# Attention in a transformer block: the seventh and eighth key tile of a unit join the third pair in the softmax sums

**Profile.** The page is one execution under the profiler, slowest core; times in us unless marked ns, Lnnn a source line. Parts: engine busy times, 40 slices in busy tenths (PEclk is TensorE's granted clock), DMA queues, the critical chain, the costliest instruction groups (busy, mean ns, idle before and its releaser), DMA issues. The chain is left out here.

```text
span 2864.6 us, 76638 instructions
## 1 busy us (share of the span) xinstructions
PE 2707.6 (95%) x27921; PEld 1223.7 (43%) x27921; DVE 1846.6 (64%) x3152; ACT 1640.1 (57%) x2595; POOL 1619.7 (57%) x843
## 2 busy tenths in 40 slices
PE   5888879999999999999999999999689999999999
PEld 4333423443454443444444454444334444444444
DVE  6767548888887888878888878888532332233221
ACT  2233304888888888878888888888531233123312
POOL 1556733888887887877888878878621012101210
PEclk9998977999999999999999999999889999999999
DMA  5554441002002002011020020020111011101100
GB/s 218 163 167 135 147 113 45 26 23 54 27 18 61 20 25 56 25 32 42 26 54 25 20 63 20 22 60 17 44 40 45 1 45 45 45 0 45 45 15 15
DMA packets 120226, 149.50 MB, mean 52 GB/s; under 512 B 20369, under 2 KB 85009, under 8 KB 118845
## 3 DMA queue, kind: packets, MB, share of 16 engines
q1 hardware_dynamic: 119006, 143.74, 16.7%
q10 hardware_dynamic: 868, 0.86, 0.1%
HBM read 101.54 MB, written 42.75 MB: 50 GB/s over the span
## 5 line engine op out<-in xcount | busy, mean ns | idle before, releaser
L1093 DVE TENSOR_REDUCE block_max<-max_ps 128x1 f32<-128x512 f32 x2128 | 1345.7, 684 | 271.3 <-PE max_ps L1150 260.7
L1068 ACT ACTIVATE probs<-st_ps,sc 128x512 f32<-128x512 f32 x2048 | 1269.2, 685 | 337.6 <-PE st_ps L1190 332.1
L1005 POOL TENSOR_TENSOR psum<-probs 128x1024 f32<-128x1024 f32 x512 | 1206.8, 2378 | 368.6 <-PE l_ps L1216 368.6
L1150 PE MATMUL max_ps<-kst,qst 97*32 97x512 f16 x8512 | 872.0, 389 | 20.2 <-DMA kst<-mask_add 19.8
L1190 PE MATMUL st_ps<-qst,kst 99*32 99x512 f16 x8192 | 826.2, 380 | 14.9 <-issue 10.6
L1205 PE MATMUL o_ps<-probs,vst 128*32 128x512 f32 x4112 | 538.4, 592 | 0.0
L1150 PEld LDWEIGHTS max_ps<-kst,qst 97*32 97x32 f16 x8512 | 256.4, 97 | 433.3 <-DVE block_max L1093 259.0
L1190 PEld LDWEIGHTS st_ps<-qst,kst 99*32 99x32 f16 x8192 | 246.0, 96 | 365.3 <-ACT probs L1068 142.7
L1385 PE MATMUL u_ps<-hC,w 128*128 128x512 f16 x1536 | 333.5, 379 | 1.8 <-ACT hC L1471 0.7
L1395 PE MATMUL y_ps<-w,gh 128*128 128x512 f16 x1536 | 334.0, 379 | 0.0
L1517 POOL TENSOR_TENSOR hC<-hfC,hC 128x512 f16<-128x512 f32 x32 | 36.0, 1157 | 476.8 <-ACT hC L1471 476.8
(11 more groups left out here) (114 smaller groups left out, 1504.2 us busy)
## 6 DMA issues: line engine op xcount, KB each, us to landing
raw<-in_L_cond_ff_w SPq DMA_DIRECT2D x16, 1024.0 KB, 7.2
kst<-k_hi SPq DMA_DIRECT2D x18, 512.0 KB
vst<-v SPq DMA_DIRECT2D x9, 1024.0 KB, 11.4
qst<-q_hi SPq DMA_DIRECT2D x68, 128.0 KB, 2.8
inv_sum<-inverses SPq DMA_DIRECT2D x132, 64.0 KB, 2.0
xs<-in_x SPq DMA_DIRECT2D x8, 1024.0 KB, 7.7
v<-vt SPq DMA_DIRECT2D x8, 1024.0 KB, 5.0
xsC<-in_x SPq DMA_DIRECT2D x8, 1024.0 KB, 8.3
```

Of the source, the lines that this page charges most:

```text
L1005: pool.tensor_tensor(psum2[:, j % 2, heads, :], probs[:, k % NSLOT, heads, :], probs[:, (k + 1) % NSLOT, heads, :], ALU.add).then_inc(sums ...
L1068: act.activation(probs[:, kt % NSLOT, hd, :], st_ps[:, n % RING, :], ACT.Exp, scale=keep["sc"][:, C_ALPHA:C_ALPHA + 1]).then_inc(probs_rea ...
L1093: dve.reduce_max(block_max[:, par, j // NQ, j % NQ:j % NQ + 1], max_ps[:, slot, :], AX.X).then_inc(max_used, 1)
L1150: mm = pe.matmul(max_ps[c:c + HD, use % RING, :], qst[0:rows, u % NSLOT, hd, qt * P + c:qt * P + c + HD], kst[0:rows, u // NQ % 2, hd, kc ...
```

**Starting point.**

| | before |
|---|---|
| median of 3 runs | 2863.96 us (2862.93 to 2868.14) |
| the profiled execution: its time, its span | 2866.45 us, 2864.6 us |
| PE, DVE, ACT, POOL busy in the whole span | 2707.6, 1846.6, 1640.1, 1619.7 us |
| from 900 to 1400 us, in attention: PE, DVE, ACT, POOL busy | 495.74, 416.98, 414.98, 404.48 us |
| the same stretch: POOL's adds waited for the matmuls of the sums (L1216) | 97.7 us, 81 times |
| the same stretch: mean of one add of a pair for two heads (L1005) | 2376 ns |

**Computes.**

```python
# B, S, H, NH = 2, 2048, 512, 16;  HD = 32;  float32
h = ada_norm(x, cond, ...)
q, k, v = heads(h @ wq + bq), heads(h @ wk + bk), heads(h @ wv + bv)
q, k = rotary(q), rotary(k)
scores = einsum('bhqd,bhkd->bhqk', q, k) / sqrt(HD)     # masked
attn = softmax(scores, axis=-1)
out = einsum('bhqk,bhkd->bhqd', attn, v)
x = x + out @ wo + bo
return x + gelu(ada_norm(x, cond, ...) @ ff_w1 + ff_b1) @ ff_w2 + ff_b2
```

**Patch.** Within a unit, the pair with index 3 (`LONG`, the seventh and eighth key tile) no longer gets a slot of `psum2` of its own. Its two key tiles are added one after the other, in place, to the slot that holds pair 2. That makes 18 adds on GpSimd per unit where there were 16, and seven groups of matmuls for the sums where there were eight: the one for pair 2 alone, two pairs after it, is left out, and the one two pairs after pair 3 reads both. The semaphores count accordingly, and ScalarE waits for each of the two single tiles before it writes their slots of `probs` again.

```diff
+        LONG = 3
+        GROUPS = PAIRS - 1
+        ADDS = 2 * PAIRS + 2
+        def added(kt, half):
+            j = kt // 2
+            return 2 * j + half + 1 + (2 * (kt % 2) if j == LONG else 2 if j > LONG else 0)
+        def group_of(j):
+            return j if j < LONG else j - 1
+        def slot_of(u, j):
+            return (GROUPS * u + group_of(j)) % 2
...
-                def add_pair(unit, j):
+                def add_pair(unit, u, j):
...
-                        pool.wait_ge(sums_used, PAIRS * unit + j - 1)
+                        pool.wait_ge(sums_used, GROUPS * unit + group_of(j) - 1)
...
+                def add_to_group(unit, u, j):
+                    for kt in (2 * j, 2 * j + 1):
+                        for hp in range(2):
+                            heads = slice(2 * hp, 2 * hp + 2)
+                            total = psum2[:, slot_of(u, j), heads, :]
+                            pool.wait_ge(sums_ready, ADDS * unit + added(kt, hp) - 2)
+                            pool.wait_ge(probs_ready, GH * (KT * unit + kt) + 2 * hp + 2)
+                            pool.tensor_tensor(total, total, probs[:, kt % NSLOT, heads, :], ALU.add).then_inc(sums_ready, 1)
...
                         for j in range(PAIRS):
-                            add_pair(unit, j)
+                            if j == LONG:
+                                add_to_group(unit, u, j)
+                            else:
+                                add_pair(unit, u, j)
                             if j == MULTIPLY_AFTER:
                                 multiply(unit - 1)
...
-                                if hd % 2 == 0 and kt % 2 == 0:
+                                if hd % 2 == 0 and (kt % 2 == 0 or (kt - NSLOT) // 2 == LONG):
-                                    act.wait_ge(sums_ready, 2 * (PAIRS * unit + kt // 2 - NSLOT // 2) + hd // 2 + 1)
+                                    n_before, old = divmod(kt - NSLOT, KT)
+                                    act.wait_ge(sums_ready, ADDS * (unit + n_before) + added(old, hd // 2))
...
-                def sums(unit, j):
+                def sums(unit, u, j):
+                    if j == LONG - 1:
+                        return
                     if j == 0:
                         pe.wait_ge(out_copied, 2 * unit)
-                    pe.wait_ge(sums_ready, 2 * (PAIRS * unit + j + 1))
+                    pe.wait_ge(sums_ready, ADDS * unit + added(2 * j + 1, 1))
                     for hd in range(GH):
-                        mm = pe.matmul(l_ps[hd * HD:(hd + 1) * HD, :], ones[:, :], psum2[:, j % 2, hd, :],
+                        mm = pe.matmul(l_ps[hd * HD:(hd + 1) * HD, :], ones[:, :], psum2[:, slot_of(u, j), hd, :],
                                        start=j == 0, stop=j == PAIRS - 1)
                     mm.then_inc(sums_used, 1)
```

More of the change, by code:

```diff
@@ L877, in attention_stage @@
         probs_used = sem("probs_used", "tensor", KT - LAG)
-        sums_ready = sem("sums_ready", "gpsimd", 2 * PAIRS)
-        sums_used = sem("sums_used", "tensor", PAIRS - LAG)
+        sums_ready = sem("sums_ready", "gpsimd", ADDS)
+        sums_used = sem("sums_used", "tensor", GROUPS - LAG)
         out_copied = sem("out_copied")
@@ L1001, in add_pair @@
                         k = 2 * j
-                        pool.wait_ge(sums_used, PAIRS * unit + j - 1)
+                        pool.wait_ge(sums_used, GROUPS * unit + group_of(j) - 1)
                         pool.wait_ge(probs_ready, GH * (KT * unit + k + 1) + 2 * hp + 2)
-                        pool.tensor_tensor(psum2[:, j % 2, heads, :], probs[:, k % NSLOT, heads, :],
+                        pool.tensor_tensor(psum2[:, slot_of(u, j), heads, :], probs[:, k % NSLOT, heads, :],
                                            probs[:, (k + 1) % NSLOT, heads, :], ALU.add).then_inc(sums_ready, 1)
+                def add_to_group(unit, u, j):
[6 more added lines that the diff above has]
+                            pool.tensor_tensor(total, total, probs[:, kt % NSLOT, heads, :], ALU.add).then_inc(sums_ready, 1)
                 def split_low(before, par):
@@ L1043, in copy_sums @@
                 def copy_sums(before):
-                    act.wait_ge(sums_used, PAIRS * (before + 1))
+                    act.wait_ge(sums_used, GROUPS * (before + 1))
                     act.wait_ge(sums_stored, 16 * before)
@@ L1237, in unit_body @@
                                 before_or_now(products, unit, u, it, 2 * j + 1 - LAG, KT)
-                        before_or_now(lambda unit, u, j, it: sums(unit, j), unit, u, it, j - LAG, PAIRS)
+                        before_or_now(lambda unit, u, j, it: sums(unit, u, j), unit, u, it, j - LAG, PAIRS)
                 pe.wait_ge(mask_row_ready, 16)
@@ L1258, in _ @@
                 for n in range(LAG):
-                    sums(NU, PAIRS - LAG + n)
+                    sums(NU, BODY - 1, PAIRS - LAG + n)
 def feed_forward_stage(nc, d, keep):
```

**Predicted.** TensorE was taken to bound the attention stage: 27.5 us saved by leaving out 32 groups, less 6 to 10 us of new waiting, gave about 20 us net and 2844 us, range 2834 to 2857.

**After the run.** About level: a run takes 0.48% less time than it did.

| | before | after |
|---|---|---|
| median | 2864.71 us (2862.93 to 2868.14, 6 runs) | 2850.58 us (2846.82 to 2855.95, 6 runs) |
| span of the profiled execution | 2864.6 us | 2849.4 us |

The ratio is 0.9952, with a 95% interval of 0.9939 to 0.9965: 14 us faster, where about 20 were forecast and 27.5 would be the whole of the groups left out.

What follows compares the result with a forecast made beforehand.

Steps and rivals of the forecast that it cites:

- TensorE is the bound, and a group is worth 0.86 us: Attention stage: TensorE busy nearly without a break; one group of sums less in each of 32 units removes 27.5 us.
- A loss of 0.2 to 0.3 us per unit: Where the group is gone, five blocks follow each other; the fourth and fifth wait for PSUM slots, 6 to 10 us in all.
- GpSimd falls about 3 us behind and catches up within the unit: Two more adds, 4.7 us per unit, fit in GpSimd's about 8 us to spare; some 3 us behind, caught up at unit end.
- The strongest way to the other side: Late GpSimd holds up ScalarE, then TensorE: some 1.5 us per unit against 0.86 saved, ending near 2884 us; slower had 0.06.

**Why the forecast came near, and which step was wrong.**

The forecast was 2844 us, 20 us faster, from 2834 to 2857; measured were 2850.58 us, 14 us faster. The time lies in the range, but one step of the sum was wrong and another cost was missing from it.

**The main cause.** TensorE bounds attention, and the change takes one group of four float32 matmuls from each of 32 units. A unit without a pause went from 48.91 to 48.10 us, so the groups gave 25.9 us. Of these, 11.8 us went back in longer pauses. The larger part, 9.8 us, was lost in the fifth unit of each of the loop's four trips, where TensorE waited for its own code behind the loads of keys and values. At the jumps back to the start of the loop 3.0 us more were lost, and in the first units 1.0 us less. With the loads cut down in both kernels, the change was worth 24.1 us. With the full loads and TensorE's code moved by 177 additions to an unused semaphore ahead of the loop, the fifth units cost 1.7 us instead of 15.0, and the changed kernel took 2838.77 us instead of 2850.58.

- **TensorE is the bound, and a group is worth 0.86 us.** Right: 0.81 us were measured in every unit without a pause, and leaving out the matmuls alone, with GpSimd as before, gave the same 48.10 us.
- **A loss of 0.2 to 0.3 us per unit, since five blocks then follow each other without a pause for VectorE and ScalarE.** Wrong in size: the blocks slowed by 0.02 us twice, about 0.05 us per unit and 1.6 us in all, where 6 to 10 were forecast. VectorE reads eight blocks in 4.98 us without a break and so costs TensorE almost nothing; the forecast had the fourth and fifth block find their slots just read or not yet free.
- **GpSimd falls about 3 us behind and catches up within the unit.** Right: the four single adds took 9.39 us, the last pair of the unit waited for TensorE again, and ScalarE waited for GpSimd 0.9 us in 500 us. With the group left out and GpSimd's 16 adds as before, the time was no better, 2854.22 us.
- **What was not in the sum: longer pauses.** TensorE's code in the loop became 17 instructions per unit shorter, so the ends of its 16 KB blocks moved against the loads. In the fifth unit of each trip a block came late, TensorE stood still for 2.23 to 2.78 us after the third of four matmuls, and in two of the four trips the granted clock then fell to half. The fifth units cost 15.0 us above undisturbed ones, before 5.2. The jumps back to the start of the loop cost 13.2, before 10.2; TensorE stood still there as long as before (7.44 us in all, before 7.47), but the clock fell after all three jumps, where before it fell after one. That the forecast of 20 us came near is luck: a loss that hardly came, 1.6 us of the 6 to 10, stood in for the 11.8 us that were not seen.
- **The strongest way to the other side, GpSimd so late that ScalarE and TensorE wait.** It did not occur: those 0.9 us in ten units are all that ScalarE waited.

The Trainium skill, "Runtime: NRT & Kernel Launch", section "Instruction fetch mechanics", says that an engine's code is fetched in 16 KiB blocks of 256 instructions and calls the cost of crossing into the next one "mostly hidden". The trace agrees on the size (244 packets, 4.00 MB) and, for the units without a pause, on the crossing; beside the loads of keys and values the crossing was not hidden, and TensorE stood still for up to 2.78 us.

**What stays open.** That the place of the code sets the length of the pauses in the fifth units is shown for the changed kernel. That the kernel before would pause as long with its code at a worse place is only argued: two shifts of its code, by 128 and 195 instructions, left its fifth units at 2.7 and 0.2 us, below its own 5.2. The pauses at the jump back (10.2 to 18.7 us in these runs, also with the loads cut down) were not taken apart; they too changed when the code was moved, and why the clock fell after more of them in the changed kernel is not shown.

**What to carry to other kernels.**

Time one undisturbed period of a loop before and after a change: here it gave 0.81 us per unit, while the total mixed this with pauses of another cause. A pause named "issue" in the middle of a group of matmuls that share one wait pointed here to code that had not arrived; look then for its instruction packets and for bulk loads beside them. Where a gain in a long unrolled loop is about half of the one that was counted, shift the code by some instructions at a place where the engine waits anyway, before the change is blamed: here that alone was worth 11.8 us between the medians and 8.0 us in the profiled loops, with the changed kernel; with the kernel before, two shifts left the time as it was.

**What the runs showed of the hardware that I had not expected.**

- A semaphore addition on TensorE is not free: 128 of them ahead of the loop took 6 us, 17 of them between matmuls 1.65 us per unit. Behind blocks of maxima, where TensorE waited for VectorE, 177 to 195 of them left ScalarE's first copy of the sums within 1.5 us of its place.
- A pause of 2.2 us costs more than itself when the granted clock falls behind it: blocks then came every 0.43 us instead of 0.22 for some microseconds, and the fifth unit was 4.31 us above an undisturbed one. In a trip where the clock held, a pause of the same 2.23 us cost 2.63 us.
